# VectorE's pairwise products with both operands from SBUF instead of one from PSUM

## The diff under test

VectorE's repeated operand is taken from the copy of the members in `ringed` (SBUF) and no longer from `members` (PSUM). The other operand came from `ringed` already. TensorE's transposes of quad q+2, which overwrite the PSUM buffer of quad q, wait for ScalarE's copy of quad q in place of VectorE's second product of quad q, and stand ahead of the wait for that product.

```diff
                     dve.wait_ge(s_ringed, quad + 1)
                     if quad >= 2:
                         dve.wait_ge(s_score, quad - 1)
-                    here = members[:, quad % 2, 0:U * G].rearrange("p (u i) -> p u i", i=G)
+                    here = ringed[:, quad % STEP, :, 0:G]
                     for k0, nk, done in ((1, ROWS_FIRST, s_first_rows),
                                          (1 + ROWS_FIRST, rows_dve(quad) - ROWS_FIRST, s_edve)):
                         nc.vector.tensor_tensor(rows_of(quad, k0, nk), repeated(here[:, :, XH:G], nk),
...
                     if quad >= 1:
                         gates_behind(quad - 1)
+                    if quad + 2 < QUADS:
+                        pe.wait_ge(s_ringed, quad + 1)
+                        transpose_quad(quad + 2)
                     pe.wait_ge(s_edve, quad + 1)
-                    if quad + 2 < QUADS:
-                        transpose_quad(quad + 2)
                     pe.wait_ge(s_epool, quad + 1)
                     make_scores(quad, 1).then_inc(s_score, 1)
```

## What the kernel has to compute

```python
# B, G, D, HID = 512, 48, 256, 30
first = jnp.sum(first_embed[group][..., 0], axis=1)
v = person_embed[group]                      # B x G x D
iu, ju = np.triu_indices(G, k=1)             # 1128 pairs
e = v[:, iu, :] * v[:, ju, :]
h = sigmoid(einsum('bpd,dh->bph', e, W1) + b1)
a = sigmoid(einsum('bph,ho->bpo', h, W2) + b2)[..., 0]
second = einsum('bpd,bp,d->b', e, softmax(a, axis=1), p)
return sigmoid(first + second) * 2.0 - 1.0
```

## The kernel as it stood

| what | value |
|---|---|
| median of three runs | 785.13 us |
| the profiled execution: its own time, its span | 785.61 us, 783.9 us |
| VectorE (DVE) busy | 770.8 us, 98% |
| TensorE (PE) busy | 752.6 us, 96% |
| GpSimd (POOL) busy | 695.2 us, 89% |
| ScalarE (ACT) busy | 621.9 us, 79% |
| granted TensorE clock, mean | 0.997 |
| idle of VectorE ahead of its products | 2.1 us in 256 instructions |

### Profiler output for the unedited kernel

The page is one execution under the profiler, slowest core; times in us unless marked ns, Lnnn a source line. Parts: engine busy times, 40 slices in busy tenths (PEclk is TensorE's granted clock), DMA queues, the critical chain, the costliest instruction groups (busy, mean ns, idle before and its releaser), DMA issues.

```text
span 783.9 us, 39593 instructions
## 1 busy us (share of the span) xinstructions
PE 752.6 (96%) x17928; PEld 412.1 (53%) x17928; DVE 770.8 (98%) x345; ACT 621.9 (79%) x1644; POOL 695.2 (89%) x370
## 2 busy tenths in 40 slices
PE   4799999999999999999999999999999999999996
PEld 1355555555555555555555555555555555555554
DVE  6999999999999999999999999999999999999997
ACT  3579888887888888887887888888888888888544
POOL 6999998989899898998989899898988989888875
PEclk9999999999999999999999999999999999999998
DMA  4122332222232322322222232222223223222522
GB/s 48 34 49 43 53 51 44 49 44 44 50 53 38 52 47 40 54 45 48 47 42 48 47 51 46 49 43 47 49 43 54 41 45 51 41 51 45 176 65 58
DMA packets 25160, 39.75 MB, mean 51 GB/s; under 512 B 16348, under 2 KB 16592, under 8 KB 24992
## 3 DMA queue, kind: packets, MB, share of 16 engines
q0 software_dynamic: 10496, 28.02, 22.5%
q1 hardware_dynamic: 14136, 9.19, 4.2%
q10 hardware_dynamic: 360, 0.00, 0.0%
HBM read 32.64 MB, written 4.48 MB: 47 GB/s over the span
## 4 chain that ended last, share of the span: by engine, by line
DVE 68%; PE 13%; issue 13%; DMA 2%; POOL 2%; SPq 1%; ACT 1%; DVEq 0%; POOLq 0%; ACTq 0%
DVE pairs L450 68%; PE score L527 7%; PE members L515 2%; PE by_member L539 2%; POOL gathered L303 1%; PE gates_of L551 1%; SPq L286 1%; DMA gathered<-in_table_dram,soon_idx 1%; POOL pairs L328 0%; DMA last_sums<-hidden 0%; DMA heads_rows<-in_table_dram,heads_idx 0%; SPq L277 0%; PE by_member L521 0%; DMA raw_soon<-in_r_group_dram 0%; DMA gate_rows<-gates 0%
## 5 line engine op out<-in xcount | busy, mean ns | idle before, releaser
L450 DVE TENSOR_TENSOR pairs<-members,ringed 128x3784 f32<-128x3784 f32 (+2 forms) x256 | 749.2, 3003 | 2.1 <-ACT ringed L656 1.6
L328 POOL TENSOR_TENSOR pairs<-ringed 128x1720 f32<-128x1720 f32 (+1 forms) x128 | 464.8, 3631 | 28.1 <-PE score L527 24.1
L527 PE MATMUL score<-pairs,weights 128*32 128x452 f32 x4096 | 448.4, 553 | 3.1 <-DVE pairs L450 2.9
L662 ACT ACTIVATE scaled<-heads,weights 128x160 f32<-128x160 f32 x961 | 354.8, 564 | 0.0
L303 POOL DMA_INDIRECT gathered<-in_table_dram,person_idx x186 | 181.0, 973 | 38.3 <-issue 31.5
L702 ACT ACTIVATE hidden<-score,bias 128x904 f32<-128x904 f32 x127 | 129.3, 1018 | 98.3 <-PE score L527 95.4
L527 PEld LDWEIGHTS score<-pairs,weights 128*32 128x32 f32 x4096 | 115.5, 109 | 143.4 <-issue 128.2
L539 PEld LDWEIGHTS by_member<-ringed,scaled 128*32 128x32 f32 x10240 | 141.3, 110 | 82.1 <-issue 76.5
L539 PE MATMUL by_member<-ringed,scaled 128*32 128x47 f32 (+3 forms) x10240 | 150.1, 205 | 8.9 <-issue 5.6
L515 PE MATMUL members<-ident,gathered 128*128 128x128 f32 (+1 forms) x512 | 128.8, 303 | 2.7 <-DMA gathered<-in_table_dram,soon_idx 2.7
L551 PEld LDWEIGHTS gates_of<-hidden,gate_w 128*32 128x32 f32 x2976 | 77.0, 110 | 58.4 <-issue 45.3
(11 more groups left out here) (83 smaller groups left out, 63.6 us busy)
## 6 DMA issues: line engine op xcount, KB each, us to landing
gate_rows<-gates SPq DMA_DIRECT2D x372, 5.9 KB
gathered<-in_table_dram,person_idx POOLq DMA_INDIRECT x186, 3.8
sum_rows<-hidden SPq DMA_DIRECT2D x124, 17.6 KB
scaled<-gate_rows SPq DMA_DIRECT2D x1, 1692.0 KB, 7.6
scaled<-sum_rows SPq DMA_DIRECT2D x1, 1692.0 KB, 13.6
heads_rows<-in_table_dram,heads_idx POOLq DMA_INDIRECT x32, 3.6
scaled<-gate_rows SPq DMA_DIRECT2D x1, 493.5 KB, 4.5
scaled<-sum_rows SPq DMA_DIRECT2D x1, 493.5 KB, 5.7
```

The costliest lines, as they stand in the source:

```text
L328: nc.gpsimd.tensor_tensor(rows_of(quad, k0, ROWS + 1 - k0), repeated(ringed[:, quad % STEP, :, XH:G], ROWS + 1 - k0), ring_from(quad, k0, ...
L450: nc.vector.tensor_tensor(rows_of(quad, k0, nk), repeated(here[:, :, XH:G], nk), ring_from(quad, k0, nk), ALU.mult).then_inc(done, 1)
L527: last = nc.tensor.matmul(score[CT * t:CT * (t + 1), quad % 2, s, 0:BANK], weights[:, c, :], pairs[:, quad % 2, c, t, s * BANK:(s + 1) * B ...
L662: last = nc.scalar.activation(scaled_w[:, block % 2, c, :, h], heads[:, block % 2, c, :], ACT.Copy, scale=weights[:, c, h:h + 1])
```

## Measured

The edit cost 66.0% of the run time.

The kernel now takes 1304.18 us in the median (1303.3 to 1304.77, four runs) against 785.95 us (784.93 to 788.98) before: 1.660 times as long, 95% interval 1.657 to 1.663. The profiled execution has a span of 1302.2 us. The mean granted TensorE clock fell from 0.997 to 0.828, while TensorE's busy share fell from 96% to 68%.

The account below looks back on a forecast made before the run. The prediction took VectorE's and GpSimd's products, excluding each other, to bound the kernel: at least 9.46 us and up to 11.2 us per group. It took 10 us for each of 128 groups, with 34 us outside: 1310 us, range 1220 to 1450.

Parts of the forecast that it names:

- The pace is VectorE's, 5.86 us per quad, and 34 us lie outside the loop: Main loop before the change: VectorE's two products start every 5.86 us per group of four; 128 periods make 750 us.
- the 0.05 us that leaving PSUM might have saved: VectorE's products, if reading side by side with GpSimd's: about 0.05 us saved per group, 780 us; faster by over 0.5%: 0.07.
- VectorE and GpSimd exclude each other: Products in the loop: with both VectorE inputs in SBUF, the engines cannot read side by side; slower by over 0.5%: 0.86.
- A quad costs at least 5.86 + 3.60 = 9.46 us, 1245 us in all: Loop, per group of four: VectorE's 5.86 us plus GpSimd's product of 3.60 us; 128 groups and 34 us make 1245 us.
- VectorE keeps the lead through back-to-back instructions, GpSimd's product comes late and the second scores follow: up to 11.2 us: Loop, per group: GpSimd's product comes late, second scores of 1.73 us follow; up to 11.2 us per group, 1465 us.
- 10 us per quad in all: Whole loop: 10 us taken per group, as two pair buffers hide part of the late GpSimd product; 1310 us.

## Afterwards

### Why the prediction came out, and where its steps missed

The main cause: with both operands in SBUF, VectorE's products and GpSimd's product, which reads both its operands from SBUF, can no longer run side by side. Each waits for the end of the other's instruction. With the changed operand alone, and the transposes left where they stood, the kernel took 1305.3 us, as with the whole change (1304.2 us). With GpSimd's product replaced by a memset of the same elements, VectorE's products were back at 4.10 and 1.94 us and the kernel took 858.5 us. With only the gathers taken off GpSimd and its product kept, the kernel still took 1223.4 us: 437 of the 518 us are the product's exclusion. It is not a clash over one buffer, as both engines read `ringed` before the change too, and GpSimd's product took 3.60 us beside VectorE's then, as it takes now when VectorE is idle.

The prediction was 1310 us, in 1220 to 1450. Point by point:

- *The pace is VectorE's, 5.86 us per quad, and 34 us lie outside the loop.* So it was before the change. The prediction read the lack of gaps from two starts that lie 5.86 us apart; what shows it is that VectorE idled only 2.1 us ahead of its 256 products. With neither product nor gathers on GpSimd the loop again ran at 5.87 us per quad, so nothing else in the change costs anything, and the 0.05 us that leaving PSUM might have saved did not appear.
- *VectorE and GpSimd exclude each other.* Right, but its ground was thin. It rested on one pair of rows before the change: a gather of 7.29 us beside 31 VectorE operations from SBUF to SBUF, which multiply one tensor by one number per partition. That two products exclude each other was a step from there that only the runs show. The Trainium skill, page "SBUF — State Buffer", section "Who interferes with whom", says that a VectorE instruction with two SBUF inputs contends with a GpSimd instruction that reads SBUF and not with one that only writes it. The trace agrees on both halves: beside the product VectorE's short instruction took 5.24 us, beside the 1.55 us memset 1.94 us.
- *A quad costs at least 5.86 + 3.60 = 9.46 us, 1245 us in all.* This term was 0.2 us too large. Without gathers a quad took 9.25 us: 3.39 us more than the 5.86 us of VectorE alone and not 3.60, and the short VectorE product took 5.23 us in the mean in place of 1.93. With the long product cut in two, even the full kernel with its gathers took only 1231.3 us, below that floor.
- *VectorE keeps the lead through back-to-back instructions, GpSimd's product comes late and the second scores follow: up to 11.2 us.* The wait at the end of this chain occurs, but the step that leads to it failed. VectorE does wait for scores that follow GpSimd's product, 178 us in all. But it does not keep that product out: issued at 564.31 us, during a long VectorE product, it ended 3.36 us after it, and the short product waited for it. What makes GpSimd late is its gathers, to which the sum gave no price although a waiting gather was its evidence. They took 2.77 us in the mean in place of 0.97 and made GpSimd 95% busy. With the gathers off GpSimd and its product kept, VectorE's waits fell from 179.6 to 10.6 us and 81 us came back; cutting VectorE's long product in two, which shortens the gathers' waits, gave back 73 us.
- *10 us per quad in all.* The time gave 9.91 us ((1302.2 - 34) / 128). That it came so near is luck. The floor was 0.21 us too high, and 0.54 us were added for VectorE's lead, which does not exist; left out were the 0.66 us (9.91 less 9.25) that came back when the gathers were taken off GpSimd.

The lower TensorE clock is not the main cause: with the gathers off GpSimd the mean granted clock was 0.897 and VectorE waited only 10.6 us ahead of its products, yet 437 us of the loss remained. Whether the clock has a part in the other 81 us stays open. In the timeline after the change, the second scores at 570.99 us took 3.24 us in place of 1.73, with a granted clock of 0.50 (1.2 GHz) between 571.5 and 574.0 us, and VectorE waited 1.70 us for them. As an estimate from these figures, scores of the old length would have let VectorE's long product start at about 572.85 us, ahead of the GpSimd product issued at 573.53; no run shows what a quad costs in that order.

### What to carry to other kernels

Before moving an operand from PSUM to SBUF, ask what GpSimd runs at the time: with one operand in PSUM two elementwise streams ran fully side by side here, with both in SBUF they took turns, and a quad without gathers grew by 3.39 of the 3.60 us of the other engine's product. Where they must take turns, short instructions help (73 us here): GpSimd runs one instruction after the other, its gathers included, and in the loop each that met a VectorE product waited for its end. And read such a case from single instructions on the timeline, since the means show four operations that became slower without saying who waits for whom.

### What the runs showed of the hardware beyond that

- A gather issued by GpSimd waits for a VectorE product with two SBUF operands, but does not hold one up: with the memset in place of GpSimd's product the gathers took 2.49 us in place of 0.97 and the products kept 4.10 and 1.94 us. In the loop it ended some 0.7 to 0.9 us after the end of the product it met. Near the start one gather took 12.05 us, through four products in a row, in the kernel with a memset for GpSimd's product and the loop's gathers on SyncE. With the memset alone the same gather took 12.03 us, and with the long product cut in two 12.20 us, through six products; why that one didn't get in at the first boundary stays open.
- The product that waits loses a little less than the other's length: a quad without gathers grew by 3.39 us (9.25 less 5.86) beside a GpSimd product that takes 3.60 us alone. GpSimd's product got in at the next boundary between two VectorE products: none in the trace after the change lasted past the end of a second one.
- VectorE's product took the same time with its repeated operand in SBUF (4.09 us, with a memset for GpSimd's product and the loop's gathers off GpSimd) as in PSUM (4.09 us, before the change).
